# First layer's attention: the value products move between the turned blocks of a pair's two steps

## The edit

ScalarE does the exponential of the next step (t+1) between its copies of steps t-1 and t, where it did both copies first. TensorE does the pair's two quarters of value products (and, at a unit's end, the turn of the inverse) between the turned blocks of t-1 and of t, where it did them after both.

```diff
                 for t in range(1, STEPS0, 2):
                     copied0(t - 1, 0)
+                    if t + 2 < STEPS0:
+                        exp0(t + 1)
                     copied0(t, 0)
                     if t + 2 < STEPS0:
-                        exp0(t + 1)
                         exp0(t + 2)
...
                     if r + 1 < PAIRS0:
                         scores0(r + 1)
                     turned0(t - 1)
-                    turned0(t)
                     if t >= GROUPS:
                         for i in (t % GROUPS - 1, t % GROUPS):
                             values0(t // GROUPS * GROUPS - GROUPS, i)
+                    turned0(t)
```

## The program it belongs to

```python
scores = jnp.einsum('bkgld,bksd->bkgls', q, k) * scale
scores = scores + encoder_attention_mask[:, :, None, :, :]
attn = jax.nn.softmax(scores, axis=-1)
out = jnp.einsum('bkgls,bksd->bkgld', attn, v)
out = out.transpose(0, 3, 1, 2, 4).reshape(b, l, H)
out = out @ Wo + bo
x = out + hidden_state
```

## Where the time went without the edit

| | |
|---|---|
| device time, median of 3 | 2609.98 us |
| profiled execution, time / span | 2607.51 / 2605.7 us |
| busy share of the span: PE, PEld, DVE, ACT, POOL | 98%, 81%, 66%, 58%, 50% |
| 120 to 200 us (first layer, batch 0): PE, PEld, DVE, ACT busy in 80.00 us | 79.85, 60.63, 77.48, 73.89 us |
| the same, granted TensorE clock | 1.00 |
| 1420 to 1500 us (first layer, batch 1): PE, PEld, DVE, ACT busy | 79.85, 60.96, 77.36, 73.74 us |

### Its profile

How to read it: one execution, slowest core, us unless ns; L and a number is a source line. 1 busy time by engine, 2 the same in 40 slices (tenths; PEclk the granted TensorE clock), 3 DMA queues, 4 the chain that set the end, 5 groups by cost and what they waited for, 6 DMA issues and landing times.

```text
span 2605.7 us, 48680 instructions
## 1 busy us (share of the span) xinstructions
PE 2565.0 (98%) x17432; PEld 2123.0 (81%) x17432; DVE 1711.7 (66%) x2600; ACT 1502.2 (58%) x2360; POOL 1310.4 (50%) x746
## 2 busy tenths in 40 slices
PE   7999999999999999999989999999999999999999
PEld 5777788888888888888867777888888888888887
DVE  6999776666656656665269996665666666666541
ACT  5999455555445555545459994555545555554543
POOL 1244246666544666555603433466656446665644
PEclk8999999999999999999999999999999999999999
DMA  8311034354423445442472110335545134544522
GB/s 216 99 51 68 34 82 117 99 130 126 106 68 91 107 105 132 117 113 72 154 169 80 59 61 33 100 99 123 133 99 130 44 100 99 129 127 105 132 70 65
DMA packets 83633, 263.30 MB, mean 101 GB/s; under 512 B 20096, under 2 KB 24336, under 8 KB 77088
## 3 DMA queue, kind: packets, MB, share of 16 engines
q1 hardware_dynamic: 82496, 260.80, 37.6%
q10 hardware_dynamic: 992, 0.52, 0.1%
HBM read 135.39 MB, written 8.40 MB: 55 GB/s over the span
## 4 chain that ended last, share of the span: by engine, by line
PE 86%; issue 4%; POOL 3%; DVE 2%; ACT 2%; DMA 1%; SPq 1%; POOLq 0%; DVEq 0%; ACTq 0%
PE ps_m L1070 20%; PE ps_t L1070 17%; PE ps_s L1070 15%; PE ps_t L1209 6%; PE ps_m L1332 6%; PE ps_t L1332 6%; PE ps_m L1225 5%; PE ps_m L1209 4%; PE ps_s L1192 3%; POOL pT_lo L537 2%; PE ps_m L1265 1%; PE ps_m L1080 1%; SPq L455 1%; POOL v L537 1%; ACT p L815 1%
## 5 line engine op out<-in xcount | busy, mean ns | idle before, releaser
L537 POOL TENSOR_TENSOR pT_lo<-pT_lo,pT_hi 128x1024 fp32r<-128x1024 f32 x220 | 529.0, 2405 | 503.7 <-ACT pT_hi L723 498.9
L723 ACT ACTIVATE pT_hi<-pT_lo 128x1024 fp32r<-128x1024 f32 x224 | 237.7, 1061 | 331.9 <-DMA pT_lo<-pb 331.9
L861 ACT ACTIVATE p<-ps_s,nm 128x1024 f32<-128x1024 f32 x256 | 284.9, 1113 | 205.4 <-DVE nm L1751 204.7
L1748 DVE TENSOR_REDUCE nmx<-ps_s 128x1 f32<-128x1024 f32 x256 | 309.8, 1210 | 121.2 <-PE ps_s L1070 121.2
L1070 PE MATMUL ps_s<-kT,qT 128*128 128x512 f32 x1536 | 384.7, 393 | 1.0 <-ACT p L861 1.0
L1767 DVE STREAM_TRANSPOSE pb<-p 128x1024 f32<-128x1024 f32 x224 | 278.1, 1241 | 112.4 <-ACT p L861 109.0
L1070 PEld LDWEIGHTS ps_s<-kT,qT 128*128 128x128 f32 x1536 | 281.1, 188 | 57.5 <-ACT p L861 2.7
L1672 DVE CUSTOM_DVE_ANT_0 sm<-ps_s,mask 128x1024 f32<-128x1024 f32 x256 | 305.0, 1220 | 28.1 <-PE ps_s L1192 24.3
L815 ACT ACTIVATE p<-sm,nm 128x1024 f32<-128x1024 f32 x256 | 290.9, 1141 | 8.1 <-DVE nm L1672 7.2
L1070 PE MATMUL ps_t<-ctxT,wa 128*128 128x512 f32 x1080 | 256.0, 390 | 0.0
L1070 PE MATMUL ps_m<-hT,wa 128*128 128x512 f32 x1008 | 243.9, 393 | 2.4 <-POOL wa L537 1.6
(11 more groups left out here) (181 smaller groups left out, 4590.5 us busy)
## 6 DMA issues: line engine op xcount, KB each, us to landing
pT_lo<-pb SPq DMA_DIRECT2D x896, 128.0 KB, 2.3
stg_qk<-in_wqk SPq DMA_DIRECT2D x40, 1024.0 KB, 7.5
stg_vo<-in_wo SPq DMA_DIRECT2D x48, 512.0 KB, 3.5
wob<-in_wo SPq DMA_DIRECT2D x32, 512.0 KB, 3.6
stg_vo<-in_wv SPq DMA_DIRECT2D x32, 512.0 KB, 3.6
q_stack<-scr_q SPq DMA_DIRECT2D x48, 128.0 KB, 4.2
st_ctx<-in_ctxT SPq DMA_DIRECT2D x8, 512.0 KB, 6.1
scr_q<-parts SPq DMA_DIRECT2D x8, 512.0 KB, 6.7
```

The source lines that it names most:

```text
L537: return nc.gpsimd.tensor_tensor(out, x, f32(hi), ALU.subtract)
L723: return nc.scalar.activation(out, in_, ACT.Copy)
L861: nc.scalar.activation(p[t % 2][:], ps_s[t % 2][:], ACT.Exp, bias=nm[:, i:i + 1], scale=SCALE1, accum_out=sums[:, i:i + 1]).then_inc(exp_d ...
L1748: nc.vector.tensor_reduce(nmx[:, i:i + 1], ps_s[t % 2][:], AX.X, ALU.max, negate=True)\
```

## A guess before measuring

The prediction took TensorE to set the pace in the first layer's attention loop. It summed 2610 - 2.6 + 20 = 2627 us, 8 in 10 between 2611 and 2636, slower 0.77.

## Measured

Run time went up by 0.95%.

The changed kernel takes 2633.99 us (median of 4, 2631.11 to 2636.21) against 2608.99 us (median of 4) for the kernel before: ratio 1.0095, 95% interval 1.0081 to 1.0109, 25 us slower. The profiled execution took 2631.11 us with a span of 2629.3 us, 23.6 us above the span before.

What follows compares the result with a forecast made beforehand.

Steps and rivals of the forecast that it cites:

- The wait: TensorE, first value products of a unit: stands 0.65 to 0.7 us for VectorE's normalised product, 30 times, +20 us.
- The inverse's transpose: First layer's attention loop: the inverse's transpose now sits beside other transposes and saves 0.15 us once a unit.
- The plain round: TensorE's round per pair: one more change of shape, 0.10 us of waiting gone; 3.68 us, no gain.
- forecast of -2.6 us for everything but the wait: First layer: a unit of four pairs goes from 14.91 to about 14.83 us; 32 units give -2.6 us.
- ScalarE's exponential: TensorE's turned blocks: 0.10 us per pair is waiting for ScalarE's exponential and copy; the change removes it.
- The other side: First layer: shape changes almost free, VectorE the limit, wait hidden; 16 us less, 2594 us; chance of faster 0.13.

## Looking back

### Why the prediction was right, and which terms were off

**The main cause.** TensorE sets the pace of the first layer. It works in pairs of steps: the scores of the pair, two sets of turned blocks (the transposes of one step's probabilities each), and value products; four pairs make a unit. The change costs 25 us (ratio 1.0095), and most of it comes from the first value products of a unit, which now wait for VectorE's normalised product of the unit before. VectorE makes that product between the two maxima of the same pair. Before, two sets of turned blocks (about 1.8 us of TensorE work) lay between the scores and these value products, and the product was ready in time; now only one set does. TensorE's load pauses 0.88 us there instead of 0.17, in 30 units: 21 us. The rest, 2.4 us, is one more pause at a change of shape in every pair, less what the new order frees. With the value products put back in that one pair of each unit, and left moved in the other three, the kernel took 2613.29 us against 2608.83 before; with them moved in that one pair alone it took 2632.45 us. Those two runs place most of the loss in the pair that opens a unit, and the trace names the wait.

**The wait.** The prediction took 0.65 to 0.7 us of this wait in 30 units, +20 us, from the times at which scores and the normalised product stood in the old trace. Measured 0.71 us in 30 units, 21 us. It was right in mechanism and place, and in size to 1 us. Nothing absorbed the wait, because VectorE's chain starts from the same scores: the normalised product ended 2.34 us after the pair's scores began, before (172.04 - 169.70) and after (178.02 - 175.68).

**The inverse's transpose.** At a unit's end TensorE also turns the inverse denominators. The prediction had this save 0.15 us per unit by standing beside other transposes. It costs 0.11 us now instead of 0.26: right.

**The plain round: mis-sized.** The round is TensorE's time for one pair. The prediction gave it 3.68 us, against 3.66 before; it takes 3.72. The pause from value products to turned blocks was 0.20 as forecast, but the pause from turned blocks to scores was taken as 0.12, from the one place in the old trace where scores followed a transpose, a single one behind value products. Behind a full set of turned blocks it is 0.17. A unit without the wait is 4 x 3.72 + 0.11 = 14.99 us, not 14.83: 5 us over 32 units. That, with 1 us from the wait, is the difference between the forecast 17 us and the 23.6 us of the spans. The forecast of -2.6 us for everything but the wait had the wrong sign: it came to +0.08 us per unit, 2.6 us.

**ScalarE's exponential: wrong in its cause.** The turned blocks of a pair go in four groups through three PSUM banks, and TensorE waited 0.10 us ahead of the fourth. The prediction said that this was waiting for ScalarE's exponential and copy and would go because ScalarE's order changed. With that order alone changed the kernel took 2609.62 us, no different from 2608.83, and the round stayed at 3.66. The wait is the time by which filling the first block's bank and copying it out (1.40 us) outlasts the three blocks ahead of the fourth (1.28 us in that run, a wait of 0.12). ScalarE's copy has a part in it, the exponential has none in this round: it ended just before the copy started and looked like the cause. In the changed kernel the 0.10 is gone all the same, because the value products stand between. That this term of the sum came out is luck. ScalarE's new order does matter to the change as a whole: with TensorE's order alone changed the kernel took 2733.78 us (one time), as the next exponential then stood behind the late copy.

**The other side.** The prediction's rival had the changes of shape almost free, the wait hidden, VectorE as the limit and the kernel 16 us faster. It did not come about: the pauses at a change of shape are 0.17 and 0.20 us in the new place, the wait is in the round in full, and VectorE is busy for 76.08 us of 80, less than the 77.48 before.

### What to carry to other kernels

When work moves earlier on the engine that sets the pace, list every semaphore that it waits on and see in the old trace when each is given, measured from an event that stays in place (here the scores of the same pair); here a wait that 1.8 us of work had hidden came to 21 us. Look at rare iterations as well as the common one: here one pair in four carried more than four fifths of the loss. And when two things end within 0.1 us of each other ahead of a wait, move one alone and measure before calling it the cause.

### What was unexpected of the hardware

At a granted clock of 1.00 (the 2.4 GHz level) the pause in TensorE's weight loads at a change of shape depended on what ran before it: 0.36 us from scores (48 rows) to transposes, 0.20 from value products (32 columns) to transposes or scores, 0.17 from a full set of transposes to value products or scores, and 0.12 from a single transpose (the inverse's, 169.58 to 169.70 in the kernel before) to scores. The profile puts the 0.36 us down to ScalarE's exponential 96 times in the kernel before; in the kernel after the same pause has the same length and is put down to no engine, so it is not a wait for the exponential. Cutting the turned blocks of a pair in two thus cost 0.17 us of pauses; the round grew by only 0.06, because the 0.10 ahead of the fourth block went.
